# A transformer layer: attention in 64-row halves with a fixed timetable for the fill work, and x for the second layer norm fetched early

## The diff under test

Value products and fill work are cut into halves of 64 rows. Rows 0 to 63 go to one bank while rows 64 to 127 go to another, and a second pass, one step later, swaps the banks; the second pass waits until the first is done. Value products take two units at a time, so the exponentials have six places and not four. The fill work gets a fixed list of steps in the 40 units; in the unit in which a group begins it goes ahead of the value products. The bound of a pair goes through DRAM: four maxima each of q and k (8 values) are stored, read back to all partitions, and reduced by VectorE and GpSimd. For the second layer norm each row tile of x has a place of its own; eight are fetched in the last pair and the rest as places come free, the mean of the new x is worked out from known means, and the sum of squares is made on ScalarE. In the head the loads of x from the fourth tile on wait for the weight of the values.

```diff
+    at = {i: [] for i in range(PER_PAIR)}
+    def both(first, steps, kind, *key):
+        for n in range(8):
+            at[first + n * steps // 8].append((kind,) + key + (n // 4, n % 4))
+    if c < 4:
+        for si in range(NB):
+            both(1 + 6 * si, 5, "qk", c + 1, si)
+        at[28].append(("nrm", c + 1))
+        both(29, 5, "v", 4 * c)
+        both(35, 5, "v", 4 * c + 2)
+    elif c < ND - 1:
+        for si in range(NB):
+            both(1 + 7 * si, 6, "qk", c + 1, si)
+        at[31].append(("nrm", c + 1))
+    else:
+        for j in range(4):
+            both(18 + 5 * j, 4, "wo2", j)
+            at[18 + 5 * j + 3] += [("lnz", j)]
+            if j >= 1:
+                at[18 + 5 * j + 3] += [("lnx", j - 1)]
+            if j >= 2:
+                at[18 + 5 * j + 3] += [("sq", j - 2)]
+    return at
...
+            begins = u % 2 == 1 and u >= 3 and (u - 3) in GROUP_BEGIN
+            if begins:
+                yield from fill[i]
+            if u % 2 == 1 and u >= 3:
+                yield ("av", u - 3, 0)
+            if u % 2 == 0 and u >= 4:
+                yield ("av", u - 4, 1)
                 if u - 3 in GROUP_END:
                     g = GROUP_END[u - 3]
                     yield ("fin", g)
                     due.setdefault(u + 5, []).append(("recip", g))
                     due.setdefault(u + 11, []).append(("scale", g))
+            if not begins:
+                yield from fill[i]
             for ev in due.pop(u, []):
                 yield ev
-            while todo and todo[0][0] <= done / total + 1e-9:
-                yield todo.pop(0)[1]
-    yield ("mask", NU - 1) if is_diag(NU - 1) else ("none",)
-    for u in range(NU - 3, NU):
-        yield ("av", u)
+            if ("nrm", c + 1) in fill[i]:
+                due.setdefault(u + 1, []).append(("bst", c + 1))
+                due.setdefault(u + 3, []).append(("bld", c + 1))
+                due.setdefault(u + 8, []).append(("bmx", c + 1))
...
+        def halves(c, key, ph, i, ready, done, parts):
+            if ph == 0 and i == 0:
+                claim(6)
+                claim(7)
+                for w in ready:
+                    pe.wait_ge(*w)
+            if ph == 1 and i == 0:
+                n["fh"] += 1
+                pe.wait_ge(m_fh, n["fh"])
+            for kc in (2 * i, 2 * i + 1):
+                for k in range(2):
+                    u = (k + ph) % 2
+                    r = slice(64 * k, 64 * k + 64)
+                    lhs, rhs = parts(u, kc)
+                    m = pe.matmul(bank(6 + u), lhs[r, :], rhs[r, :],
+                                  start=(ph == 0 and kc == 0), stop=(ph == 1 and kc == ND - 1),
+                                  skip_group_check=True)
+                    if ph == 1 and kc == ND - 1:
+                        m.then_inc(done, 1)
+            if ph == 0 and i == 3:
+                m.then_inc(m_fh, 1)
+        def qk_halves(c, si, ph, i):
+            halves(c, si, ph, i, [(m_wqk[c % 3], 16 * (c // 3 + 1))], m_qp,
+                   lambda u, kc: (wqk_at(c, "qk"[u])[:, 128 * kc:128 * (kc + 1)], xt(si, kc, 0, 512)))
...
+                v0, step = ev[1:]
+                swap = (v0 // 2 + step) % 2
+                g = 4 * UNITS[v0][0] + UNITS[v0][1]
+                if step == 0:
+                    pe.wait_ge(m_ex, v0 + 2)
+                    if is_diag(v0 + 1):
+                        pe.wait_ge(m_mk, DIAG_NO[v0 + 1])
+                    if v0 in GROUP_BEGIN:
+                        pe.wait_ge(m_ve, VE0 if g < 16 else 2 * VE0)
+                        pe.wait_ge(m_vo, NJ)
+                        claim(4)
+                        claim(5)
+                        if g > 0:
+                            pe.wait_ge(m_oc, 2 * g)
+                else:
+                    pe.wait_ge(m_ah, v0 // 2 + 1)
+                for u in (v0, v0 + 1):
+                    c, b, kt, off, w = UNITS[u]
+                    for k in range(2):
+                        i = (k + swap) % 2
+                        r = slice(64 * k, 64 * k + 64)
+                        m = pe.matmul(bank(4 + i)[:, off:512], v_at(kt, c)[r, 64 * i:64 * i + 128],
+                                      p_at(u)[r, 512 * i:512 * i + w],
+                                      start=(step == 0 and u in GROUP_BEGIN),
+                                      stop=(step == 1 and u in GROUP_END), skip_group_check=True)
+                    if step == 1:
+                        m.then_inc(m_av, 1)
+                if step == 0:
+                    m.then_inc(m_ah, 1)
...
-                if u >= 4:
-                    act.wait_ge(m_av, u - 3)
+                if u >= 6:
+                    act.wait_ge(m_av, u - 5)
...
+            elif ev[0] == "sq":
+                j = ev[1]
+                act.wait_ge(m_x1, j + 1)
+                act.wait_ge(m_nm, j + 1)
+                if j >= 1:
+                    act.wait_ge(m_sqs, j)
+                act.activation(s_junk[:], x2_at(j), AF.Square, bias=lncell(j, 8), scale=1.0,
+                               accum_out=lncell(j, 11)).then_inc(m_sqs, 1)
...
+            v.wait_ge(m_nl, 16 * (c + 1))
+            if c >= 2:
+                v.wait_ge(m_nb, c - 1)
+            v.reduce_max(bmx[:, 4 * (c % 2):4 * (c % 2) + 2], s_bb[:, 0:8].rearrange("p (n w) -> p w n", w=2),
                          axis=AX.X).then_inc(m_tx, 1)
...
-                v.scalar_tensor_tensor(x_at(j), z_at(j), lncell(j, 1), x_at(j), ALU.mult,
+                v.wait_ge(m_x2[j], 16)
+                v.scalar_tensor_tensor(x2_at(j), z_at(j), lncell(j, 1), x2_at(j), ALU.mult,
                                        ALU.add).then_inc(m_x1, 1)
-                for h in range(2):
-                    v.wait_ge(m_x1, j + 1)
-                    v.bn_stats(bst2_at(j, h), x_at(j)[:, 512 * h:512 * (h + 1)]).then_inc(m_bs, 1)
-                    n["bs"] += 1
-                v.wait_ge(m_bs, n["bs"])
-                v.bn_aggr(agg2[:, 2 * (j % 4):2 * (j % 4) + 2],
-                          bst2[:, 12 * (j % 4):12 * (j % 4) + 12]).then_inc(m_sqs, 1)
             elif ev[0] == "gu":
                 k = ev[1]
...
+        def bound(c):
+            b = bmx[:, 4 * (c % 2):4 * (c % 2) + 4]
+            g.wait_ge(m_tx, c + 1)
+            step(g.tensor_tensor(b[:, 2:3], b[:, 0:1], b[:, 1:2], ALU.mult))
+            step(g.tensor_tensor(b[:, 3:4], b[:, 2:3], half, ALU.pow))
+            g.tensor_scalar(nB[:, c:c + 1], b[:, 3:4], -QSCALE, None, ALU.mult).then_inc(m_nb, 1)
...
+            elif ev == ("scale", 27):
+                g.wait_ge(m_qp, 8 * ND)
+                g.wait_ge(m_vp, 2 * NJ)
+                for j in range(8):
+                    x_again(j)
+            elif ev[0] == "lnx" and 4 <= ev[1] < NJ - 6:
+                x_again(ev[1] + 6)
+            elif ev == ("recip", 31):
+                g.wait_ge(m_av, NU)
+                gu_load(0)
+                x_again(8)
+                gu_load(1)
+                x_again(9)
+            elif ev == ("scale", 31):
+                g.wait_ge(m_on, 64)
+                gu_load(2)
+                gu_load(3)
...
+            if j == 3:
+                sp.wait_ge(m_wv, 16)
...
+        def norms_store(c):
+            sp.wait_ge(m_nx, 2 * c + 2)
+            sp.dma_start(dBnd[c],
+                         qkm[0:128:32, 2 * (c % 2):2 * (c % 2) + 2]).then_inc(m_ns, 16)
+        def norms_spread(c):
+            sp.wait_ge(m_ns, 16 * (c + 1))
+            if c >= 1:
+                sp.wait_ge(m_tx, c)
+            sp.dma_start(s_bb[:, 0:8].rearrange("p (n w) -> p n w", w=2),
+                         dBnd[c:c + 1].partition_broadcast(128)).then_inc(m_nl, 16)
```

More of the change, by code:

```diff
@@ L50, in fill_of @@
 def fill_of(c):
[L52 to L78, removed]
@@ L93, in attention_walk @@
     for c in range(ND):
[L94 to L98, removed]
+        fill = fill_of(c)
         for i in range(PER_PAIR):
-            u = lo + i
-            done += cost[i]
+            u = c * PER_PAIR + i
             yield ("score", u)
@@ L145, in wo @@
         yield ("lnx", j - 1)
+        yield ("sq", j - 1)
+    yield ("sq", 2)
+    yield ("yn", 0)
+    yield ("yn", 1)
     yield from wo(4)
     yield ("recip", 31)
-    yield ("yn", 0)
-    yield ("yn", 1)
+    yield ("t2", 0)
+    yield ("t2", 1)
+    yield ("yn", 2)
+    yield ("yn", 3)
     yield from wo(5)
+    yield ("t2", 2)
+    yield ("t2", 3)
+    yield ("yn", 4)
     yield from wo(6)
     yield ("scale", 31)
[L154 to L159, removed]
-        yield from wo(j)
[L161 to L165, removed]
-    yield ("lnx", NJ - 1)
[L167 to L173, removed]
+    for j in range(7, NJ):
+        yield ("t2", j - 3)
+        yield ("yn", j - 2)
+        yield from wo(j)
+        yield ("gu", n)
+        n += 1
+    yield ("t2", NJ - 3)
+    yield ("yn", NJ - 2)
+    yield ("lnx", NJ - 1)
+    yield ("sq", NJ - 1)
+    yield ("gu", n)
+    yield ("t2", NJ - 2)
+    yield ("yn", NJ - 1)
```

(181 more changed lines are left out.)

204 lines of the change are left out of this document (70 added, 134 removed).

## The computation

```python
def reference(X, Wq, bq, Wk, bk, Wv, bv, Wo, bo, w_gate, w_up, w_down):
    # X [8, 2048, 1024] f32; 16 heads of 64; causal; gate and up int8-valued [3072, 1024]
    def attn(x):
        q, k, v = (split_heads(x @ W + b) for W, b in ((Wq, bq), (Wk, bk), (Wv, bv)))
        s = causal_mask(einsum('bhqd,bhkd->bhqk', q, k) / sqrt(64))
        return merge_heads(einsum('bhqk,bhkd->bhqd', softmax(s), v)) @ Wo + bo
    def ffn(x):
        g, u = x @ (w_gate.T / 127), x @ (w_up.T / 127)
        return (silu(g) * u) @ (w_down.T / 127)
    x = X
    x = x + layernorm(attn(layernorm(x)))
    return x + layernorm(ffn(layernorm(x)))
```

## Where the time went without the edit

| | before |
|---|---|
| median of 3 runs | 1147.22 us (1146.97 to 1150.18) |
| profiled execution | 1146.83 us, its span 1145.3 us |
| TensorE matmul busy | 1027.5 us, 90% |
| ScalarE busy | 461.9 us, 40% |
| VectorE busy | 434.2 us, 38% |
| GpSimd busy | 197.0 us, 17% |
| chain that ended last | PE 71%, DMA 9%, DVE 9%, issue 5%, ACT 4% |

### One profiled run, no edit

The page is one execution under the profiler, slowest core; times in us unless marked ns, Lnnn a source line. Parts: engine busy times, 40 slices in busy tenths (PEclk is TensorE's granted clock), DMA queues, the critical chain, the costliest instruction groups (busy, mean ns, idle before and its releaser), DMA issues.

```text
span 1145.3 us, 16118 instructions; the slowest of 8 cores (1136.3 to 1145.3 us)
## 1 busy us (share of the span) xinstructions
PE 1027.5 (90%) x4952; PEld 414.8 (36%) x4952; DVE 434.2 (38%) x793; ACT 461.9 (40%) x522; POOL 197.0 (17%) x369
## 2 busy tenths in 40 slices
PE   2889889899889898978966999999999999999996
PEld 1433232223222222222322444444444444444443
DVE  2634353543535344443867722211211211222222
ACT  3646656657567767675422441111111111011011
POOL 2552121111202121100433301000000010011101
PEclk9999999999999999988988999999999999999999
DMA  8423101010121102011265427333333231122331
GB/s 223 169 51 62 29 21 38 20 39 11 39 48 29 39 21 44 24 50 64 93 169 169 147 98 136 56 56 56 56 56 56 47 56 19 56 93 92 111 110 56
DMA packets 36209, 80.26 MB, mean 70 GB/s; under 512 B 12896, under 2 KB 13024, under 8 KB 35872
## 3 DMA queue, kind: packets, MB, share of 16 engines
q0 software_dynamic: 9424, 27.27, 14.0%
q1 hardware_dynamic: 26272, 51.79, 13.8%
q10 hardware_dynamic: 432, 0.17, 0.1%
HBM read 89.43 MB, written 17.04 MB: 93 GB/s over the span
## 4 chain that ended last, share of the span: by engine, by line
PE 71%; DMA 9%; DVE 9%; issue 5%; ACT 4%; SPq 1%; POOL 1%; DVEq 0%; ACTq 0%; POOLq 0%
PE ps L651 14%; PE ps L634 13%; PE ps L627 13%; PE ps L568 9%; PE ps L449 8%; PE ps L548 6%; DMA s_xs<-x 5%; PE ps L437 5%; ACT s_p L711 3%; DVE s_oab L852 3%; DVE s_xs L889 2%; DVE s_q L866 1%; PE ps L605 1%; DMA s_wv<-wv 1%; DMA den<-s_oab 1%
## 5 line engine op out<-in xcount | busy, mean ns | idle before, releaser
L711 ACT ACTIVATE s_p<-ps,s_small 128x1024 bf16<-128x1024 f32 (+1 forms) x320 | 307.9, 986 | 157.4 <-PE ps L548 151.7
L568 PE MATMUL ps<-s_p,s_v 128*128 128x512 bf16 (+3 forms) x640 | 182.9, 361 | 43.3 <-DVE s_oab L852 43.3
L634 PE MATMUL ps<-s_xt,s_gu 128*128 128x512 bf16 x768 | 183.1, 382 | 6.6 <-DVE s_h L904 6.6
L627 PE MATMUL ps<-s_xt,s_gu 128*128 128x512 bf16 x768 | 181.4, 379 | 0.0
L651 PE MATMUL ps<-s_wd,s_h 128*128 128x512 bf16 x768 | 165.9, 379 | 0.0
L904 DVE TENSOR_TENSOR s_h<-s_stg,ps 128x512 bf16<-128x512 bf16 x96 | 66.0, 687 | 247.3 <-PE ps L634 247.3
L732 ACT ACTIVATE s_stg<-ps 128x512 bf16<-128x512 f32 x96 | 57.3, 596 | 241.8 <-PE ps L627 241.8
L449 PE MATMUL ps<-s_xt,s_wqk 128*128 128x512 bf16 x512 | 144.7, 387 | 0.0
L548 PE MATMUL ps<-s_q,s_k 64*128 64x512 bf16 (+3 forms) x640 | 118.1, 365 | 7.4 <-ACT s_p L711 5.9
L634 PEld LDWEIGHTS ps<-s_xt,s_gu 128*128 128x128 bf16 x768 | 75.2, 98 | 98.9 <-issue 9.7
L651 PEld LDWEIGHTS ps<-s_wd,s_h 128*128 128x128 bf16 x768 | 75.1, 98 | 90.6
(11 more groups left out here) (65 smaller groups left out, 660.5 us busy)
## 6 DMA issues: line engine op xcount, KB each, us to landing
s_xs<-x SPq DMA_DIRECT2D x36, 512.0 KB, 5.0
s_gu<-wgu POOLq DMA_DIRECT2D x24, 512.0 KB, 5.1
s_r<-inv SPq DMA_DIRECT2D x64, 128.0 KB, 2.8
x<-s_xs SPq DMA_DIRECT2D x16, 512.0 KB, 2.9
y<-s_xs SPq DMA_DIRECT2D x16, 512.0 KB, 2.9
s_x<-x SPq DMA_DIRECT2D x12, 512.0 KB, 16.1
s_wd<-wd POOLq DMA_DIRECT2D x24, 256.0 KB, 5.9
s_wqk<-wqk POOLq DMA_DIRECT2D x8, 512.0 KB, 5.7
```

The costliest lines, as they stand in the source:

```text
L568: m = pe.matmul(bank(4 + i)[:, off:512], v_at(kt, c)[:, 64 * i:64 * i + 128], p_at(u)[:, 512 * i:512 * i + w], start=(u in GROUP_BEGIN), s ...
L627: m = pe.matmul(bank(bg), s_gu[:, 2048 * (hc % 4) + 128 * kc: 2048 * (hc % 4) + 128 * (kc + 1)], xt(si, kc, 0, 512), start=(kc == 0), stop ...
L634: m = pe.matmul(bank(bg + 1), s_gu[:, 2048 * (hc % 4) + 1024 + 128 * kc: 2048 * (hc % 4) + 1024 + 128 * (kc + 1)], xt(si, kc, 0, 512), sta ...
L711: act.activation(dst, src, AF.Exp, bias=nB[:, c:c + 1], scale=QSCALE).then_inc(m_ex, 1)
```

## On the chip

Faster: a run takes 2.4% less time than it did.

The changed kernel takes 1122.05 us in the median against 1148.7 us before, measured beside it: a ratio of 0.9762, with an interval of 0.9733 to 0.979. It is faster, by 27 us and not by 77. The profiled execution took 1121.48 us, with a span of 1119.9 us. Medians are over all executions, ratios and their intervals leave out those in which one group of cores ran at a lower clock, and in the last three rows of the table of stages two of the eight cores did, which makes attention there 1 to 3 us longer.

The account below looks back on a forecast made before the run. TensorE was taken to set the pace in attention. Attention saves 60 us (55 plus 20, less 15 for ScalarE) and the second layer norm 17, so 1147 less 77 gives 1070 us, range 1040 to 1106.

Parts of the forecast that it names:

- not by 77: Whole kernel: predicted saving of 77 us, from 1147 to 1070 us.
- the sign: Whole kernel: the change makes it faster, chance 0.87.
- 60 us off attention: Attention: predicted net saving of 60 us, after giving back 15 us to ScalarE.
- The price of changing between 64-row and 128-row work: Attention, TensorE: entering and leaving 64-row work costs 0.17 us per unit, about 55 us in all; nearly all goes.
- That the waits for the output banks would fall by 20 us: Attention, TensorE: fill work ahead of a group's first product saves 20 of the 43 us waiting for output-bank eviction.
- That 15 us would be lost to ScalarE as the new limit: Attention: ScalarE's exponentials become the limit in many units, giving back 15 us.
- That the bound through DRAM would come out even: Bound of a pair, now through DRAM: taken as even, no gain or loss.
- That the second layer norm would save 17 us: Second layer norm: early fetch of x and sum of squares on ScalarE save some 17 us of TensorE's 19 us wait.
- The rival, that two 64-row matmuls would not overlap in long runs: Attention: long runs of 64-row pairs stay at 0.32 us a pair, whole about 1165 us; chance of slower 0.10.

Follow-up runs that it names:

- the last three rows of the table of stages: Changed kernel with late fetch of x and late weights: 0.9854; with close fetch of x: shortest execution 1125.3 us; with first pair's bound for all pairs: 0.9732.

## Looking back

### Why the prediction had the sign right and the size wrong

The main cause of the 27 us is the cut into 64-row pairs. With full-height (128-row) matmuls put back, and all else as in the changed kernel, it took 1149.94 us, no faster than before (1.0014). The cut shortens attention by 33 us. The rest of the attention change lengthens it by 24 us, and the second layer norm is 23 us shorter; the difference to the measured 27 us is in the other stages and in the spread of the cores. Of the 24 us, 11 are waits that the cut itself needs, as below, so that with them the cut is worth some 22 us.

The main cause of the miss is waiting. The prediction took 60 us off attention: 55 us of running time and 20 us of waits for the output banks saved, 15 us lost to ScalarE. Attention became 10 us shorter: TensorE's running time fell by 46 us, and its waits rose by 36 us, from 53.5 to 89.3.

**The price of changing between 64-row and 128-row work, 55 us of TensorE's time: right.** Between the full-height kernel and the changed one TensorE's running time in attention fell from 423.3 to 369.8 us, by 53.5 us. That holds some microseconds of TensorE's clock: at its lower level a score pair takes 0.43 us and not 0.21, and with the running time there counted by half, an estimate, the fall is some 50 us. The Trainium skill's page "TensorEngine Tiling (Array Packing)", section "Tiling Modes", says that changing the tiling mode drains the engine; the traces agree, with 0.32 us for a score pair between full-height matmuls and 0.21 us among 64-row ones. That 46 us of it showed between the kernel before and the changed one goes with the clock: in attention it stood at the lower level for 37.5 us before and 58.0 us after, at a cost of some 6 us by the same estimate. The prediction had no term for that.

**That the waits for the output banks would fall by 20 us: wrong, and this is the step that failed.** It was argued that fill work ahead of a group's first product would cover them. They stayed, 42.8 us before and 43.3 after on the mean of the cores. And two waits that the sum put at nothing rose beside them: for the evictions of the fill work from 3.3 to 14.4 us, and for the masks from nothing to 10.2 us. With the 15 us for ScalarE the prediction counted 5 us less waiting; it came out 36 us more. Three things were missed, each with a run behind it; what they cost overlaps and can't be added up:

- A half product writes to both output banks and takes two units, so it waits for both copies, and for the second unit's exponential and mask. With full-height matmuls, waiting for one unit and one bank at a time shortened attention by 11 us, and the waits for the output banks were 29.8 us instead of 38.7. So the fill did cover some of them, 13 us less than before, where a bank was waited for alone. The Trainium skill's page "TensorEngine Tiling (Array Packing)", section "Restrictions and Gotchas", says that row tiles can't write to the same bank at once. No run here tries that; this kernel's halves go to different banks.
- VectorE works through its list in order, and the fill work is now evicted two banks at a time, so the copies stand behind evictions, scalings and masks. With the copies cut to 32 columns attention was 20 us shorter, and with the scalings cut to 32 columns 13 us.
- Eight tiles of x fetched in the last pair hold up the small transfers of the softmax sums. With four fetched there, the kernel took 1114.0 us, 8 us less than the changed one, and the last pair 57.0 instead of 62.2 us.

**That 15 us would be lost to ScalarE as the new limit: near in size, but half of it for another reason.** TensorE's waits for exponentials rose by 12 us, from 6.1 to 17.9 us on the mean of the cores. With the first pair's bound used for all pairs they were 11.8 us, so half of the rise is the next item. ScalarE itself idled more before its exponentials, 174.5 us instead of 157.4 on the slowest cores.

**That the bound through DRAM would come out even: nearly.** The exponentials of the sixth to eighth pairs began some 2 us late for it; shifting them by the first pair's bound saved 6 us in the fifth to seventh pairs, of which half came back in the last, and 3 us of attention.

**That the second layer norm would save 17 us by fetching x early and by the sum of squares on ScalarE: right, somewhat low, at 23 us.** TensorE's waits in this stage fell from 24.5 to 8.1 us on the mean of the cores, by 16 us, and VectorE's wait for x, 18.0 us before, is gone. The rest goes with the clock, which stood at its lower level for 20.5 us of the stage before and 3.4 us after. Fetching x one row tile ahead of its use made this stage 8.7 us longer than a fetch a few row tiles ahead. Loading the first gate and up weights of the feed-forward part as late as before, which the prediction didn't count, made it 10.0 us longer. Fetching eight tiles in the last pair added nothing to that. What the squares on ScalarE saved by themselves stays open.

**The rival, that two 64-row matmuls would not overlap in long runs: it did not happen.** Eight of 512 columns take 0.87 us, as four full-height ones do at 0.22 us each.

### What to carry to other kernels

A saving on the busiest engine is worth only what the engines that feed and clear its buffers can follow: here 53 us less running on TensorE became 33 us of attention. Before merging steps into pairs, list what each pair now has to wait for, and look at what stands ahead of that in the order of the engine that serves it. A prefetch wants to be early enough and no earlier: here eight tiles at once cost the small transfers on the path 5 us in the last pair and gave nothing back.

### What the runs showed of the hardware that was not expected

TensorE's clock stood at its lower level for longer in the kernel that runs it less. In the stretch from 480 to 540 us of the slowest core (window; then busy time of PE, PEld, DVE, ACT and POOL with counts, granted clock, DMA share, GB/s), the kernel before, and below it the changed one:

```profile
480.00:540.00 60.00, 47.81 (x212) 13.81 (x211) 20.52 (x48) 39.90 (x45) 3.14 (x5) 0.89 0.17 54
```

```profile
480.00:540.00 60.00, 41.75 (x306) 18.20 (x306) 21.67 (x47) 34.24 (x37) 9.79 (x19) 0.74 0.26 89
488.20:512.10 23.90, 13.32 (x78) 5.30 (x80) 6.05 (x18) 12.58 (x15) 5.28 (x11) 0.50 0.51 188
```

A granted clock of 0.74 means that TensorE stood at the lower of its two levels, 1.2 GHz, for about half of the 60 us; from 488.2 to 512.1 us it stood there throughout. Ahead of the fall it had idled for about 0.2 us in each unit at the end of the seventh pair, where no fill work is left, and the fall came within a wait of 6.8 us for one exponential at the start of the eighth. What followed ran at half speed, 0.43 us for a score pair of 512 columns:

```profile
493.45 0.40 PE L592 MATMUL ps<-s_q,s_k 64*128 64x256 bf16 x2 [6.80 <-ACT s_p L754]
497.08 0.66 PE L592 MATMUL ps<-s_q,s_k 64*128 64x512 bf16 x2
497.51 0.98 PE L619 MATMUL ps<-s_p,s_v 64*128 64x512 bf16 x4
```

Over attention, the median core was at the lower level for 37.5 us before and 58.0 us after. By an estimate that counts running time at this level by half, TensorE's running time would have fallen by 50 us without the change of clock, and not by 46. That the added waits brought the clock down was not tested by itself.
